# The first layer norm's centring and scaling moved from GpSimd to VectorE in a cross-attention block

### What is the reference?

```python
def layer_norm(x, w, b):
    mu = jnp.mean(x, axis=-1, keepdims=True)
    var = jnp.var(x, axis=-1, keepdims=True)
    return (x - mu) * jax.lax.rsqrt(var + EPS) * w + b
xq = layer_norm(x, qn_w, qn_b)                    # the first norm, which the change touches
ctx = layer_norm(context, cn_w, cn_b)
q = (xq @ q_w).reshape(B, N, H, D)
kv = (ctx @ kv_w).reshape(B, M, 2, H, D)
k, v = (kv[:, :, 0], kv[:, :, 1])
attn = jnp.einsum('bnhd,bmhd->bhnm', q, k) * scale
attn = jnp.where(xa_mask[:, None, :, :], neg, attn)
attn = jax.nn.softmax(attn, axis=-1)
out = jnp.einsum('bhnm,bmhd->bnhd', attn, v).reshape(B, N, C)
x = x + out @ proj_w + proj_b
h = layer_norm(x, n2_w, n2_b)                     # the second norm
h = jax.nn.gelu(h @ fc1_w + fc1_b, approximate=False) @ fc2_w + fc2_b
return x + h
```

### Which lines change?

```diff
--- before.py
+++ after.py
@@ -141,7 +141,7 @@
             ctx_stats_done ctx_mv_done ctx_var_done ctx_rstd_done ctx_norm_done ctx_t_psum ctx_t_done ctx_sum_done ctx_mean_done
             k_psum k_hi_done k_lo_done k_zeroed v_psum v_done q_bias_psum q_bias_done fc1_bias_psum fc1_bias_done
             q_scaled_done qw_hi_done qw_done proj_hi_done proj_w_done fc1_hi_done fc1_w_done fc2_hi_done fc2_w_done
-            stats_done moments_done mv_done rstd_done centred xn_done xb_done
+            stats_done moments_done mv_done rstd_done xn_done xb_done
             xt_psum xt_hi_done xt_lo_done q_psum q_hi_done q_lo_done mask_t_done
             smax_psum smax_done max_psum max_done kmax_done
             rows_in0 rows_in1 rows_in2 rows_in3 max_rows_in last_max_rows_in k_rows_in
@@ -351,20 +351,10 @@
                 pool.wait_ge(s["mv_done" + norm], i + 1)
                 nc.gpsimd.tensor_tensor(LN[norm]["rstd"][:], LN[norm]["var_eps"][:], neg_half[:], ALU.pow).then_inc(s["rstd_done" + norm], 1)
 
-            def centre(i):
-
-                pool.wait_ge(s["xt_psum"], KC * i)
-                nc.gpsimd.tensor_tensor(LN[""]["xn"][:], x_block(i), LN[""]["mv"][:, :, 0:1].to_broadcast([P, TILES, C]),
-                                        ALU.subtract).then_inc(s["centred"], 1)
-
-            def normalise(i):
-
-                pool.wait_ge(s["centred"], i)
-                xn = LN[""]["xn"]
-                nc.gpsimd.tensor_tensor(xn[:], xn[:], LN[""]["rstd"][:].unsqueeze(2).to_broadcast([P, TILES, C]), ALU.mult) \
-                    .then_inc(s["xn_done"], 1)
-
             def add_bias(i, bias, done):
+
+                if done == "xb_done":
+                    pool.wait_ge(s["xn_done"], i + 1)
 
                 nc.gpsimd.tensor_tensor(x_block(i), x_block(i),
                                         bias[:].unsqueeze(1).to_broadcast([P, TILES, C]), ALU.add).then_inc(s[done], 1)
@@ -414,11 +404,6 @@
                 pool.wait_ge(s["fc2_hi_done"], 1)
                 nc.gpsimd.tensor_tensor(fc2_lo[:].rearrange("p k n -> p (k n)"), fc2_raw,
                                         fc2_hi[:].rearrange("p k n -> p (k n)").bitcast(FP32), ALU.subtract).then_inc(s["fc2_w_done"], 1)
-
-            def front_norm(i):
-                inv_std(i, "")
-                centre(i)
-                normalise(i)
 
             def opening():
                 pool.wait_ge(s["q_in"], 16)
@@ -431,12 +416,12 @@
                 nc.gpsimd.tensor_tensor(qw_lo[:], q_scaled, qw_hi[:].bitcast(FP32), ALU.subtract).then_inc(s["qw_done"], 1)
                 pool.wait_ge(s["mask_in"], 16)
                 mask_rows(0)
-                front_norm(1)
+                inv_std(1, "")
                 mask_rows(1)
                 split_proj()
                 pool.wait_ge(s["bias_in"], 48)
                 add_bias(0, proj_bias, "xb_done")
-                front_norm(2)
+                inv_std(2, "")
 
             def first():
                 split_fc2()
@@ -452,7 +437,7 @@
                 mask_rows(2)
                 build_kmax(1)
                 add_bias(2, proj_bias, "xb_done")
-                front_norm(3)
+                inv_std(3, "")
                 add_bias(3, proj_bias, "xb_done")
 
             def attend(i):
@@ -470,7 +455,7 @@
                 if front:
                     mask_rows(i + 2)
                 if norm:
-                    front_norm(i + 3)
+                    inv_std(i + 3, "")
                     add_bias(i + 3, proj_bias, "xb_done")
                 if i % 2 == 0 and i + 2 < BLOCKS:
                     build_kmax((i + 2) // 2)
@@ -857,6 +842,7 @@
                         v.tensor_copy(q_bias[:], ST[1][:, 1, 0:KC]).then_inc(s["q_bias_done"], 1)
 
                 reduces(0, 0)
+                normalise(1, "", "xn_done")
                 q_low(0, 0)
                 reduces(0, 2)
                 q_low(0, 1)
@@ -871,6 +857,8 @@
                 moments(2, "")
                 reduces(0, 12)
                 q_low(1, 0)
+                dve.wait_ge(s["xt_psum"], 2 * KC)
+                normalise(2, "", "xn_done")
                 reduces(0, 14)
                 q_low(1, 1)
 
@@ -907,6 +895,8 @@
                 moments(3, "")
                 q_low(2, 0)
                 q_low(2, 1)
+                dve.wait_ge(s["xt_psum"], 3 * KC)
+                normalise(3, "", "xn_done")
 
             def attend(i):
                 for k in range(2):
@@ -959,6 +949,9 @@
                     moments(i + 3, "")
                 reduces(a, 14)
                 g_low(u, 5)
+                if norm:
+                    dve.wait_ge(s["xt_psum"], KC * (i + 3))
+                    normalise(i + 3, "", "xn_done")
                 g_low(u, 6)
                 g_low(u, 7)
                 add_out(u, 0)
```

### What did one profiled run look like?

One profiled execution on the slowest core, in us unless ns is written; L12 is line 12 of the kernel. 1 busy time (PEld: TensorE's weight loads), 2 busy tenths in 40 slices (PEclk: granted clock), 3 DMA queues, 4 the chain that ended last, 5 costly groups with the idle time before them and its releaser, 6 DMA issues.

```text
span 437.3 us, 6226 instructions
## 1 busy us (share of the span) xinstructions
PE 380.2 (87%) x2312; PEld 302.2 (69%) x2312; DVE 275.9 (63%) x583; ACT 239.2 (55%) x338; POOL 177.0 (40%) x128
## 2 busy tenths in 40 slices
PE   0686888648999979997999889997999899979997
PEld 0564556416996669946896679856994799469896
DVE  8887576356557657586557666586538853845622
ACT  3154465526456934676456934585457646863442
POOL 7385532962361623743371525653203520461200
PEclk9999698958999989998999999999999999989999
DMA  8964574763003820165104810184115602000101
GB/s 274 297 144 110 115 209 139 184 141 106 1 18 87 212 70 1 40 167 133 57 2 104 209 58 1 40 203 104 48 29 145 200 1 66 22 0 2 48 1 48
DMA packets 25253, 41.98 MB, mean 96 GB/s; under 512 B 6521, under 2 KB 8621, under 8 KB 25223
## 3 DMA queue, kind: packets, MB, share of 16 engines
q1 hardware_dynamic: 25223, 41.59, 35.7%
HBM read 8.24 MB, written 4.19 MB: 28 GB/s over the span
## 4 chain that ended last, share of the span: by engine, by line
PE 67%; DVE 13%; ACT 10%; issue 4%; POOL 4%; DMA 1%; DVEq 0%; POOLq 0%; ACTq 0%
PE scores L1007 13%; PE scores L1008 12%; PE scores L1009 12%; PE scores L1063 5%; PE heads L1073 4%; PE misc L1085 4%; PE misc L1087 3%; DVE xt_lo L721 2%; DVE neg_max L800 2%; DVE yt_lo L726 2%; ACT g_ring L582 2%; PE misc L1008 2%; PE misc L1007 2%; PE misc L1009 2%; ACT probs L534 1%
## 5 line engine op out<-in xcount | busy, mean ns | idle before, releaser
L576 ACT ACTIVATE probs<-scores,fc_bias 128x512 f32<-128x512 f32 x64 | 44.1, 689 | 87.7 <-PE scores L1009 76.0
L785 DVE TENSOR_TENSOR g_ring<-probs,g_ring 128x512 fp32r<-128x512 f32 x64 | 55.1, 862 | 47.8 <-ACT g_ring L582 47.8
L800 DVE TENSOR_REDUCE neg_max<-misc 128x4 f32<-128x312 f32 x128 | 55.8, 477 | 46.3 <-PE misc L1087 46.0
L1007 PE MATMUL scores<-fc_hi,g_ring 128*128 128x256 f32 x256 | 74.2, 290 | 12.4 <-DVE g_ring L785 12.4
L534 ACT ACTIVATE probs<-scores 78x1024 f32<-78x1024 f32 x56 | 55.3, 1017 | 35.6 <-PE scores L1063 31.5
L1009 PE MATMUL scores<-fc_hi,g_ring 128*128 128x256 f32 x256 | 73.3, 286 | 0.0
L1008 PE MATMUL scores<-fc_lo,g_ring 128*128 128x256 f32 x256 | 73.3, 286 | 0.0
L1007 PEld LDWEIGHTS scores<-fc_hi,g_ring 128*128 128x128 f32 x256 | 49.6, 194 | 17.6 <-DVE g_ring L785 15.6
L352 POOL TENSOR_TENSOR rstd<-var_eps,neg_half 128x4 f32<-128x4 f32 x16 | 16.9, 1058 | 99.3 <-DVE var_eps L716 99.3
L1007 PE MATMUL scores<-yt_hi,fc_hi 128*128 128x512 f32 x112 | 47.4, 423 | 5.0 <-ACT g_ring L582 4.7
L1008 PEld LDWEIGHTS scores<-fc_lo,g_ring 128*128 128x128 f32 x256 | 49.7, 194 | 1.6
(11 more groups left out here) (126 smaller groups left out, 777.5 us busy)
## 6 DMA issues: line engine op xcount, KB each, us to landing
stack<-mask_t SPq DMA_DIRECT2D x24, 624.0 KB
stack<-qt_hi SPq DMA_DIRECT2D x64, 128.0 KB, 3.6
x_all<-x SPq DMA_DIRECT2D x8, 512.0 KB, 4.6
stack<-qt_lo SPq DMA_DIRECT2D x32, 128.0 KB, 3.8
out<-x_all SPq DMA_DIRECT2D x7, 512.0 KB, 3.7
x_all<-fc_w SPq DMA_DIRECT2D x2, 1024.0 KB, 12.0
k_stack<-k_hi SPq DMA_DIRECT2D x32, 19.5 KB, 2.3
probs<-kv_w SPq DMA_DIRECT2D x1, 512.0 KB, 6.0
```

Of the source, the lines that this page charges most:

```text
L576: nc.scalar.activation(g_full[c % 2], hidden(c), ACT.Gelu, bias=fc1_bias[:, c:c + 1]).then_inc(s["g_full_done"], 1)
L785: v.tensor_tensor(g_lo[:, c % GS, :], g_full[c % 2], g_hi[:, c % GS, :].bitcast(FP32), ALU.subtract).then_inc(s["g_lo_done"], 1)
L800: v.tensor_reduce(neg_max[:, tt, 4 * g:4 * g + 4], MISC[u % 2][:, 0:4 * MK].rearrange("p (h k) -> p h k", k=MK), AX.X, ALU.max, negate=Tru ...
L1007: mm(dst, w_hi, a_hi, start=start and c == 0, stop=False, skip_group_check=shared)
```

### How fast was the old version?

| | |
|---|---|
| time before, median of 3 runs | 440.23 us (440.13 to 443.71) |
| the profiled execution | 439.13 us, span 437.3 us |
| PE busy | 380.2 us (87%) |
| DVE busy | 275.9 us (63%) |
| ACT busy | 239.2 us (55%) |
| POOL busy | 177.0 us (40%) |
| chain that ended last | PE 67%, DVE 13%, ACT 10%, issue 4%, POOL 4%, DMA 1% |

### What happened to the run time?

The edit cost 1.2% of the run time.

| | before | after |
|---|---|---|
| time, median of 15 runs | 440.13 us (436.48 to 443.71) | 447.21 us (441.45 to 451.27) |
| profiled execution, span | 439.13 us, 437.3 us | 447.49 us, 445.7 us |
| DVE busy | 275.9 us (63%) | 290.1 us (65%) |
| POOL busy | 177.0 us (40%) | 149.6 us (34%) |
| PE busy | 380.2 us (87%) | 386.4 us (87%) |

The change made the kernel slower: the ratio is 1.0122, with a 95% interval of 1.0085 to 1.016, some 5.4 us. The ratio leaves out slow executions, over 1.5% above the fastest of their kernel (four of the changed kernel's fifteen, 449.24 to 451.27 us); the medians don't, so they lie further apart.

A forecast was written before the change was run, and what follows sets the result against it. TensorE, busy 87% of the span, was taken to carry most of the chain of waits. Terms of +1.0, +1.2, -1.2 and about 0 us gave +1.0 on 440.2: 441.2 us, range 438.4 to 443.6.

The forecast's parts named there:

- Where TensorE can be held up: Whole kernel: POOL and DVE changes count only where they hold up TensorE, in the opening and around the first second-norm.
- The norm of block 1 in the opening, +1.0 us: Opening, DVE on the chain: norm of 1.4 us behind the first maximum, which starts at most 0.4 us sooner; +1.0 us.
- The norm of block 2 ahead of the last maxima, +1.2 us: Opening: 1.4 us norm ahead of the last two maxima, which release rows for first scores; 0.2 us slack leaves +1.2 us.
- The second norm of block 0, -1.2 us: Around the first second-norm: POOL passes of 3.8 us go, DVE's norm comes in; second power at 88.8, not 90.0; -1.2 us.
- The later blocks, 0 us: Later blocks: the 1.4 us norm fits DVE's 1.50 us idle time ahead of the seventh low part; about 0 us.

### Why was the prediction wrong?

The prediction was 441.2 us, no change, in a range up to 443.6; measured were 447.2 us, with a ratio of 1.0122 to the kernel before.

**Where TensorE can be held up: right.** It named the opening and the surroundings of the second norm of block 0. With the norms of blocks 1 and 2 alone put back on POOL the ratio was 0.999, and with blocks 3 to 7 put back instead it stayed at 1.0103.

**The norm of block 1 in the opening, +1.0 us: wrong, and this is the step that failed.** The prediction counted 1.4 us for the four operations, as the second norm takes 1.38 us, less 0.4 us for earlier maxima. The norm took 4.35 us: what the prediction had wrong is that it would run there as it does beside an idle POOL. Taking POOL's two passes out pulled its next two operations forward, the low part of the projection weights from 27.28 to 25.52 us and the bias addition from 28.51 to 26.79 us, onto DVE's norm at 25.30 to 29.65 us. Of DVE's four operations the second was held until POOL's first had ended (1.36 us) and the third until POOL's second had (2.42 us). TensorE's transposes began 3.34 us later instead of 1.0, though the first maxima began 0.94 us sooner and not 0.4; and in the stretch from 30 to 35 us its granted clock was 0.50 instead of 1.00, after it had worked 0.94 us of the 5 us before. That went with another 1.7 us in the profiled execution. The row that could have warned was the prediction's own: the kmax product took 2.50 us beside POOL, 0.81 without. I read it as a cost that goes away with POOL's passes, and did not ask what POOL would do next. With the hold taken away the size of the step was right: in the changed kernel with one wait more, that of POOL for this norm, the way from ACT's first copy of the query to the transposes was 4.59 us against 3.75 before, 0.84 us more, and 7.53 us in the changed kernel without the wait.

**This is the main cause of the loss.** One wait that holds POOL back until block 1's norm is done, with no other edit to the changed kernel, made that norm 1.37 us long and brought the ratio from 1.0122 (1.0085 to 1.016) to 1.0028 (0.9998 to 1.0059): 0.94% of 440 us, or some 4.1 of the 5.4 us, an estimate as both ratios have their intervals. It also showed at a second place. With block 1's norm on POOL and block 2's moved behind the last maxima, beside POOL's split of the fc2 weights, that norm took 7.71 us and the ratio was 1.0113; one wait on POOL made it 1.37 us and the ratio 1.0014. The Trainium skill, SBUF — State Buffer, section "Who interferes with whom", states that VectorE's second port pair is shared with GpSimd under an exclusive lock, that `tensor_scalar` can be in a mode that takes both pairs, that an operation with two SBUF inputs contends too with a GpSimd instruction that reads SBUF, and that `tensor_reduce` on trn2 does not. The traces agree: 4.35 and 7.71 us for the tensor_scalar norm, 2.50 us for the kmax product with its two SBUF inputs, and a maxima pair (`tensor_reduce`, which reads PSUM here) at 0.87 us beside POOL's bias addition in the kernel before (28.94 us).

**The norm of block 2 ahead of the last maxima, +1.2 us: the size was right where it was put.** With POOL held for block 1, ACT's copy of the maxima started 1.14 us after its fc2 copy ended; in the kernel before it follows directly. But from the first copy of the query to the second copy of the maxima that kernel takes 42.52 us against 42.29, so both norms' delays come back in the first block (22.98 us from the first maxima copy to the second, against 24.79). Why was not shown. DVE's next low part, of 128x1024, took 4.64 us beside POOL's split of the fc2 weights (2.53 before) and cost nothing there: DVE still idled 1.92 us before the next maxima.

**The second norm of block 0, -1.2 us: right.** The two powers around block 3's first norm stand 5.83 us apart in the changed kernel and 7.10 before, 1.27 us less, and 7.23 us with the norms of blocks 3 to 7 on POOL.

**The later blocks, 0 us: right in the sum.** Four of them cost 0.4 us together. DVE's seventh low part of the MLP was stretched to 2.8 us by POOL's bias addition, but the eighth, 2.19 us before in the same way, was 0.69 us.

**What stays open.** With block 1's norm alone back on POOL the kernel took 1.0071 times the time before (1.0034 to 1.0108, twelve runs), where about 1.001 was expected, though its opening was back to 42.8 us. So putting the norm back gave less than holding POOL did. The profiled executions differ elsewhere by pieces of 1 to 3 us in which the granted clock is under 1.00: 34.6 instead of 31.9 us around 260 us in one execution of that kernel, and 50.1 instead of 47.4 us in the changed kernel in a stretch near 310 us that has no first norm. The kernel that holds POOL back has 50.1 us there too, at a ratio of 1.0028. The changed kernel's own executions fell into groups, five of 15 from 441.45 to 442.02 us, and only a long one, of 447.49 us, was profiled; what the held norm costs in the short ones was not seen. Whether a shift of the timing makes such falls more frequent, and whether they are the rest of the changed kernel's loss, no run here settles.

### What carries over to other kernels?

When work moves from POOL to DVE, look not only at what leaves POOL but at what POOL does next: its following operations start sooner and may land on the moved one. A DVE duration taken from a place where POOL was idle (here 1.38 us) is a lower bound; the same four operations cost 4.35 and 7.7 us beside POOL. A wait on POOL, when its own work isn't urgent, can be cheaper than the collision (here 1.0122 to 1.0028 and 1.0113 to 1.0014).

### What did the runs show of the hardware?

- Of four DVE operations in a row (first layer norm, 128x256) beside two POOL operations in a row, each POOL operation held one. The first of DVE's, begun before POOL's (25.30 to 25.52 us), took its usual 0.40 us; the second was held to 0.15 us after the end of POOL's first, the third to 0.14 us after the end of POOL's second, and the fourth took 0.40 us. At the second place it was the same, 0.15 and 0.16 us; there the second operation's recorded start, 40.98 us, is 0.03 us ahead of POOL's, but also ahead of the end of DVE's first (41.07 us), so recorded starts this close don't tell the order. The hold grew with POOL's work: the four took 3.0 us more beside 1.31 and 2.39 us, and 6.3 us more beside 4.50 and 2.42 us. The profile shows the hold as the length of the DVE operation and not as idle time.
- For the kmax product it went by which engine began first. It took 2.50 us in the kernel before, begun 0.07 us after POOL's subtraction (22.52 to 22.45 us), and 0.81 us in the second trace with block 1's norm on POOL, begun 0.19 us ahead of it; there POOL's subtraction took 2.38 instead of 1.90 us. POOL's line of the kernel before, then the two lines of that trace:

```profile
22.45 1.90 POOL L357 TENSOR_TENSOR xn<-x_all,mv 128x1024 f32<-128x1024 f32 x1
...
22.26 0.81 DVE L846 TENSOR_TENSOR kmax<-k_hi,head_mask 128x624 fp32r<-128x624 f32 x1
...
22.45 2.38 POOL L359 TENSOR_TENSOR xn<-x_all,mv 128x1024 f32<-128x1024 f32 x1
```

- A DVE subtraction with one input in PSUM was not held: the pair of low parts at 29.73 us took 1.28 us before, beside POOL's bias addition, as in stretches where POOL is idle.
- The executions of one program fell into groups, not a cloud: the changed kernel had five of 15 runs from 441.45 to 442.02 us at a mean granted clock of 0.957, six from 446.57 to 448.05 us at 0.939 to 0.942, and four from 449.24 to 451.27 us at 0.927 to 0.943. In two traces of one program, that with block 1's norm on POOL, the second and third matmuls of the first query projection start 0.23 us apart in one (21.43 and 21.66 us) and 0.43 us apart in the other (23.69 and 24.12 us), ahead of any norm that was moved; the granted clock reads 1.00 from 20 to 25 us in both. The Trainium skill, TensorE: Matmul & The Clock Gate, section "What's actually happening", says that one kernel shows different numbers of slow matmuls from run to run; these two traces agree. A difference of 3 us between two traces proves little until the stretch is found in which it arises.
